# Image transformer inside a fused kernel: scores by image on 32-column tiles, the two halves staggered by a step

**Trace summary.** The page is one execution under the profiler, slowest core; times in us unless marked ns, Lnnn a source line. Parts: engine busy times, 40 slices in busy tenths (PEclk is TensorE's granted clock), DMA queues, the critical chain, the costliest instruction groups (busy, mean ns, idle before and its releaser), DMA issues.

```text
span 2167.5 us, 38818 instructions
## 1 busy us (share of the span) xinstructions
PE 1719.3 (79%) x11340; PEld 1207.4 (56%) x11340; DVE 1229.6 (57%) x2590; ACT 861.9 (40%) x1930; POOL 350.2 (16%) x244
## 2 busy tenths in 40 slices
PE   6995767653447469999999997968888776999998
PEld 5984655542214237777777776547777662333333
DVE  4335454454346425666666664567888663565555
ACT  2233343332220235555555554434444442333433
POOL 0003000000000000000000000004444404566552
PEclk9999677666677558999999999979999857999999
DMA  6643000000000423221221223640000016555551
GB/s 115 107 65 107 0 1 0 0 1 5 0 0 21 104 65 75 52 55 49 55 54 49 55 50 88 221 137 23 19 19 18 12 35 138 114 107 107 110 117 30
DMA packets 189972, 128.91 MB, mean 59 GB/s; under 512 B 90432, under 2 KB 175800, under 8 KB 188408
## 3 DMA queue, kind: packets, MB, share of 16 engines
q1 hardware_dynamic: 189912, 128.17, 25.6%
HBM read 94.29 MB, written 33.56 MB: 59 GB/s over the span
## 4 chain that ended last, share of the span: by engine, by line
PE 61%; DVE 15%; ACT 11%; issue 6%; DMA 4%; SPq 2%; ACTq 0%; POOL 0%; DVEq 0%; POOLq 0%
PE banks L2751 8%; PE banks L480 5%; PE banks L2764 5%; PE banks L1616 4%; PE banks L1632 4%; PE banks L2136 3%; PE banks L1604 3%; PE banks L1628 3%; PE banks L1831 3%; PE banks L1590 2%; ACT jo_q L1675 2%; ACT jo_pr L1684 2%; PE banks L688 2%; PE banks L2149 1%; PE banks L672 1%
## 5 line engine op out<-in xcount | busy, mean ns | idle before, releaser
L2374 POOL TENSOR_TENSOR ca_k<-ca_t 128x290 f32<-128x290 f32 x32 | 25.6, 799 | 1157.0 <-DVE ca_t L2311 1157.0
L2887 POOL TENSOR_TENSOR ex_gz<-ex_z,ex_gate_rows 64x928 f32<-64x928 f32 x80 | 183.2, 2318 | 142.9 <-DMA ex_gate_rows<-gates_d 114.4
L1726 DVE TENSOR_REDUCE jo_max<-banks 116x4 f32<-116x580 f32 x160 | 121.9, 762 | 146.1 <-PE banks L1604 146.1
L2823 ACT ACTIVATE ex_silu<-banks 128x464 f32<-128x464 f32 (+2 forms) x220 | 122.5, 557 | 205.1 <-PE banks L2752 202.1
L2864 DVE TENSOR_TENSOR ex_hid<-banks,ex_silu 128x464 f32<-128x464 f32 x160 | 102.4, 641 | 151.2 <-ACT ex_silu L2823 147.3
L2751 PE MATMUL banks<-ex_z,ex_wup 64*128 64x464 f32 x320 | 157.8, 593 | 11.6 <-issue 11.6
L1632 PEld LDWEIGHTS banks<-jo_v,jo_pt 128*116 128x116 f32 x1280 | 156.8, 183 | 13.2 <-issue 0.3
L2752 PE MATMUL banks<-ex_gz,ex_wup 64*128 64x464 f32 x320 | 157.9, 594 | 0.0
L1632 PE MATMUL banks<-jo_v,jo_pt 128*116 128x65 f32 x1280 | 150.8, 261 | 0.0
L1730 DVE TENSOR_TENSOR jo_sc<-banks,jo_max 116x580 f32<-116x580 f32 x160 | 121.9, 762 | 10.9
L1604 PE MATMUL banks<-jo_x,jo_q 64*116 64x145 f32 x1280 | 122.9, 311 | 1.2 <-ACT jo_q L1675 0.9
(11 more groups left out here) (440 smaller groups left out, 3656.7 us busy)
## 6 DMA issues: line engine op xcount, KB each, us to landing
po_cx<-ctx_d SPq DMA_DIRECT2D x64, 290.0 KB, 4.0
ex_gate_rows<-gates_d SPq DMA_DIRECT2D x20, 928.0 KB, 7.0
ctx_d<-jo_ctx SPq DMA_DIRECT2D x64, 280.0 KB
img<-in_x SPq DMA_DIRECT2D x96, 128.0 KB, 4.1
ex_gate_tail<-gates_d SPq DMA_DIRECT2D x160, 76.1 KB
jo_x<-xt_d SPq DMA_DIRECT2D x128, 36.2 KB, 2.1
ca_z<-zt_d SPq DMA_DIRECT2D x64, 72.5 KB, 2.2
ex_z<-zt_d SPq DMA_DIRECT2D x40, 116.0 KB, 2.6
```

Source lines behind the costliest of these rows:

```text
L2887: pool.tensor_tensor(gz[s][low, 2 * k:2 * k + 2].rearrange("c e (j p) -> c e j p", j=JG), z[s][low].rearrange("c (j p) -> c j p", j=JG).un ...
```

**Starting point.**

| | us |
|---|---|
| Time, median of 3 runs | 2169.42 (2168.44 to 2172.01) |
| Profiled execution: own time / span | 2169.29 / 2167.5 |
| Second layer of the image transformer (255.5 to 332.3) | 76.8 |
| of it busy: PE / DVE / ACT / POOL | 53.25 / 37.82 / 28.01 / 3.35 |
| mean granted TensorE clock in it (1 is full) | 0.68 |
| First norm of a half ends, in layers 1 and 2 (half 1) | 255.4, 332.28 |
| Second norm of a half ends, in layer 1 (half 1) | 310.15 |
| First mixing matmuls of half 1 in layer 2 | 364.34 |
| One bias addition / one scaling of a mean (mean of one) | 0.692 / 0.344 |

**Reference program.**

```python
for i in range(DEPTH):                      # 4 layers
    h = _ln(x, attn_ln_g[i], attn_ln_b[i])
    q, k, v = split(h @ Wqkv[i])            # 4 heads of 64
    a = softmax(einsum('bhqd,bhkd->bhqk', q, k) * scale)
    o = einsum('bhqk,bhkd->bhqd', a, v)
    x = x + o @ Wo[i] + bo[i]
    h = _ln(x, ff_ln_g[i], ff_ln_b[i])
    x = x + gelu(h @ W1[i] + b1[i]) @ W2[i] + b2[i]
```

**Modification.** PE's order becomes: half 0's transposes and projection, half 1's transposes, half 0's scores, half 1's projection, half 1's scores. In the MLP half 0's second matmul comes before half 1's first. The scores of one image are a matmul of 32 stationary columns and 2 x 17 moving ones, on the 32-column tile of that image, so that the four images of a group lie on four tiles and only wanted blocks are formed; maximum and subtraction read them from PSUM. There are four times as many score matmuls. The bias of the output projection is added to `x` before the scores, that of the MLP after the half's second norm. Scaling the sum to a mean and the subtraction become one instruction.

```diff
-            for q in F2:
-                for f in F2:
...
-                    for k in range(4):
-                        g = 4 * q + k
-                        for h2 in range(H // 2):
-                            mm = pe.matmul(ps[:, 4 * f + k, h2 * 136:(h2 + 1) * 136], tT[f][:, h2, 4 * g:4 * g + 4, :].rearrange("c b r -> c (b r)"),
-                                           hT[f][:, :, 4 * g:4 * g + 4, 0:NTOK], start=True, stop=True)
+        def scores(f, i):
...
+            for g in range(G):
+                for h2 in range(H // 2):
+                    for j in range(4):
+                        mm = pe.matmul(ps[32 * j:32 * j + 32, 4 * f + g // 4, g % 4 * 68 + h2 * 34:g % 4 * 68 + h2 * 34 + 34], tT[f][:, h2, 4 * g + j, :],
+                                       hT[f][:, :, 4 * g + j, 0:NTOK], start=True, stop=True)
...
+            turn_attention(0, i)
+            project(0, i)
+            turn_attention(1, i)
+            scores(0, i)
+            project(1, i)
+            scores(1, i)
             for q in F2:
                 for f in F2:
+                    mix(f, q, i)
+            attend(0, i)
+            attend(1, i)
+            turn_mlp(0, i)
+            mlp1(0, i)
+            turn_mlp(1, i)
+            mlp2(0, i)
+            mlp1(1, i)
+            mlp2(1, i)
...
# ScalarE
-                    for j in range(2):
-                        act.activation(sc[f][32 * j:32 * j + 32, 16 * q:16 * q + 16, :].rearrange("p (g h) n -> p g h n", g=4),
-                                       ps[32 * j:32 * j + 32, 4 * f:4 * f + 4, 0:4 * 68].rearrange("p g (h n) -> p g h n", h=4)[:, :, :, NTOK * j:NTOK * j + NTOK],
-                                       ACT.Copy).then_inc(act_s.mark(f"sc{f}{q}{j}"), 1)
+            deviation(0, i)
+            copy_attention(0, i)
+            deviation(1, i)
             act.wait_ge(pe_s.sem, pe_s.at("t_proj0", i))
...
+            copy_attention(1, i)
+            exponential(0, i)
+            exponential(1, i)
...
+            deviation_mlp(0, i)
+            copy_mlp(0, i)
+            deviation_mlp(1, i)
+            gelu(0, i)
+            copy_mlp(1, i)
+            gelu(1, i)
...
# VectorE
-        dve.tensor_scalar(mean[f][:], mean[f][:], 1.0 / C, None, ALU.mult).then_inc(S.mark(f"{k}_mean"), 1)
-        dve.wait_ge(S.sem, S.at(f"{k}_mean", i))
-        dve.tensor_tensor(cent[f][:], X4[f], wide(mean[f]), ALU.subtract).then_inc(S.mark(f"{k}_cent"), 1)
+        dve.scalar_tensor_tensor(out=cent[f][:], in0=wide(mean[f]), scalar=-1.0 / C, in1=X4[f], op0=ALU.mult, op1=ALU.add).then_inc(S.mark(f"{k}_cent"), 1)
...
+        def shift(f, i):
+            src = ps[:, 4 * f:4 * f + 2, 0:16 * NTOK].rearrange("p b (k n) -> p b k n", n=NTOK)
...
+            dve.tensor_reduce(top, src, X, ALU.max).then_inc(S.mark(f"max{f}"), 1)
...
+            dve.tensor_tensor(sc[f][:].rearrange("p (b k) n -> p b k n", b=2), src, top.unsqueeze(3).broadcast_to([128, 2, 16, NTOK]), ALU.subtract
+                              ).then_inc(S.mark(f"minus{f}"), 1)
...
+            add_bias("x_bo", W.bo, 0, i)
+            add_bias("x_bo", W.bo, 1, i)
+            shift(0, i)
             dve.wait_ge(pe_s.sem, pe_s.at("t_proj1", i))
...
             copied.then_inc(S.mark("t1"), 1)
+            probabilities(0, i)
+            shift(1, i)
+            probabilities(1, i)
             for f in F2:
                 dve.wait_ge(pe_s.sem, pe_s.at(f"attended{f}", i))
-                add_rows(("x_attn", "x_bo"), W.bo, f, 4 * f, i)
+                add_rows("x_attn", "x_bo", f, 4 * f, i)
                 norm(dve, S, f, i, act_s.sem, act_s.at(f"std_f{f}", i), 1)
+                add_bias("x_b2_", W.b2, f, i)
```

More of the change, by code:

```diff
@@ L627, in vit_phase @@
     both = lambda *names: [f"{n}{f}" for n in names for f in F2]
[L628 to L631, removed]
+    pe_s = Steps(nc, m.whole, "vit_pe", ["h_turned0", "t_proj0", "h_turned1", "scores0", "t_proj1", "scores1"] + [f"mixed{x}" for x in fq] + both("attended")
+                 + ["f_turned0", "mlp10", "f_turned1", "mlp20", "mlp11", "mlp21"])
+    act_s = Steps(nc, m.whole, "vit_act", ["ha0", "hb0", "t0", "ha1", "hb1"] + both("exp") + [f"u{x}" for x in fq]
+                  + ["std_f0", "hf0", "std_f1", "gelu0", "hf1", "gelu1"])
     act_a = Steps(nc, m.whole, "vit_act_a", both("std"))
-    ln = lambda f: [f"ln{f}_{n}" for n in ("sum", "mean", "cent", "sq", "ss", "recip", "xh")]
+    ln = lambda f: [f"ln{f}_{n}" for n in ("sum", "cent", "sq", "ss", "recip", "xh")]
     dve_a = Steps(nc, m.whole, "vit_dve_a", ln(0) + ln(1))
[L635 to L638, removed]
+    soft = lambda f: [f"{n}{f}" for n in ("rsum", "rrecip", "probs", "probs_t", "diag0_", "diag1_")]
+    dve_s = Steps(nc, m.whole, "vit_dve", both("x_bo") + ["max0", "minus0", "t1"] + soft(0) + ["max1", "minus1"] + soft(1)
+                  + [n for f in F2 for n in [f"x_attn{f}"] + ln(f) + [f"x_b2_{f}"]] + both("x_mlp"))
     pool_s = Steps(nc, m.whole, "vit_pool", ["diag2_0", "diag3_0", "diag2_1", "diag3_1"])
@@ L660, in turn, with project @@
             mm.then_inc(pe_s.mark(f"{step}{f}"), 1)
-        for i in range(DEPTH):
-            for f in F2:
[L665 to L669, removed]
-                for q in F2:
[L671 to L674, removed]
+        def project(f, i):
+            for q in F2:
+                pe.wait_ge(act_s.sem, act_s.at(f"hb{f}" if q else f"ha{f}", i))
+                for k in F2:
+                    mm = pe.matmul(ps[:, 4 * f + 2 * q + k, 0:16 * NTOK], wqk[:, i, 2 * k:2 * k + 2, :].rearrange("c h o -> c (h o)"),
+                                   hT[f][0:C, 0, 16 * q:16 * q + 16, 0:NTOK], start=True, stop=True)
+            mm.then_inc(pe_s.mark(f"t_proj{f}"), 1)
@@ new lines, in scores @@
+        def scores(f, i):
+            if f:
+                pe.wait_ge(dve_s.sem, dve_s.at("t1", i))
+            else:
+                pe.wait_ge(act_s.sem, act_s.at("t0", i))
+            for g in range(G):
[3 more added lines that the diff above has]
+                                       hT[f][:, :, 4 * g + j, 0:NTOK], start=True, stop=True)
+            mm.then_inc(pe_s.mark(f"scores{f}"), 1)
@@ new lines, in mix @@
+        def mix(f, q, i):
+            if q:
+                pe.wait_ge(act_s.sem, act_s.at(f"u{f}0", i))
+            else:
+                pe.wait_ge(dve_s.sem, dve_s.at(f"diag1_{f}", i))
+                pe.wait_ge(pool_s.sem, pool_s.at(f"diag3_{f}", i))
+            for k in range(4):
+                g = 4 * q + k
+                mm = pe.matmul(ps[:, 4 * f + k, 0:H * 4 * NTOK], xh[f][:, g].rearrange("p r c -> p (r c)"),
+                               pd[f][:, g * H:(g + 1) * H].rearrange("p h j r -> p (h j r)"), start=True, stop=True)
+            mm.then_inc(pe_s.mark(f"mixed{f}{q}"), 1)
@@ new lines, in attend, with mlp1 @@
+        def attend(f, i):
+            pe.wait_ge(act_s.sem, act_s.at(f"u{f}1", i))
+            for g in range(G):
+                for k in F2:
+                    mm = pe.matmul(ps[:, 4 * f, g * C:(g + 1) * C], mixed[f][:, k, g].rearrange("c j r -> c (j r)"), wvo[:, i, k, :], start=k == 0, stop=k == 1)
+            mm.then_inc(pe_s.mark(f"attended{f}"), 1)
+        def mlp1(f, i):
+            pe.wait_ge(act_s.sem, act_s.at(f"hf{f}", i))
+            for q in F2:
+                mm = pe.matmul(ps[:, 4 * f + q, 0:16 * NTOK], w1[:, i, :], hT[f][0:C, 0, 16 * q:16 * q + 16, 0:NTOK], start=True, stop=True)
+            mm.then_inc(pe_s.mark(f"mlp1{f}"), 1)
@@ new lines, in mlp2, with turn_attention, turn_mlp @@
+        def mlp2(f, i):
+            pe.wait_ge(act_s.sem, act_s.at(f"gelu{f}", i))
+            for g in range(G):
+                mm = pe.matmul(ps[:, 4 * f + 2, g * C:(g + 1) * C], gl[f][:, 4 * g:4 * g + 4, :].rearrange("c b r -> c (b r)"), w2[:, i, :], start=True, stop=True)
+            mm.then_inc(pe_s.mark(f"mlp2{f}"), 1)
+        def turn_attention(f, i):
+            pe.wait_ge(dve_a.sem, dve_a.at(f"ln{f}_xh", i))
+            turn(f, "h_turned", 2)
+        def turn_mlp(f, i):
+            pe.wait_ge(dve_s.sem, dve_s.at(f"ln{f}_xh", i))
+            turn(f, "f_turned", 1)
@@ L730, in scalar @@
         act.wait_ge(W.landed, 16 * W.LOADS)
[L732 to L735, removed]
         def copy_turned(f, gain, shift, block):
@@ L743, in copy_turned, with deviation, deviation_mlp, copy_attention @@
             return done
-        deviations(0)
+        def deviation(f, i):
+            act.wait_ge(dve_a.sem, dve_a.at(f"ln{f}_ss", i))
+            act.activation(rstd[f][:], ss[f][:], ACT.Sqrt, bias=eps[:], scale=1.0 / C).then_inc(act_a.mark(f"std{f}"), 1)
+        def deviation_mlp(f, i):
+            act.wait_ge(dve_s.sem, dve_s.at(f"ln{f}_ss", i))
+            act.activation(rstd[f][:], ss[f][:], ACT.Sqrt, bias=eps[:], scale=1.0 / C).then_inc(act_s.mark(f"std_f{f}"), 1)
+        def copy_attention(f, i):
+            act.wait_ge(pe_s.sem, pe_s.at(f"h_turned{f}", i))
```

(119 more changed lines are left out.)

7 lines of the change are left out of this document (removed).

**Predicted.** Latency of a chain of engines, no single engine, was taken to bound the image transformer. Gains of 17 us a layer, about 67 over the phase, less some 17 for the lower clock, gave 2119 us, between 2092 and 2146.

**Effect.** Faster: a run takes 2.9% less time than it did.

| | before | after |
|---|---|---|
| Time, median of 4 runs, us | 2170.72 (2168.44 to 2172.7) | 2107.42 (2103.36 to 2114.25) |
| Ratio after / before, 95% interval | | 0.9712 (0.9684 to 0.974) |
| Profiled execution: own time / span, us | 2169.29 / 2167.5 | 2106.68 / 2104.9 |
| Image transformer's output complete at, us | 488.58 | 425.88 |
| Rest of the span behind it, us | 1678.9 | 1679.0 |

A forecast was written before the change was run, and what follows sets the result against it.

The forecast's parts named there:

- three gains: Image transformer: MLP of one half under the other's norm, softmax under projection and scores without copies, shorter norms; about 67 us.
- a deduction of 17 us for TensorE's lower clock: Taken off the gain because the narrow matmuls, and those behind them, may meet the lower clock; some 17 us.
- TensorE, at 53 us busy in a layer of 76.8, does not bound it; latency does.: Image transformer layer: a chain of engines working one after another, 76.8 us with TensorE busy 53 us, bound by no engine.
- the stretch from norm to norm falls from 22.1 us to about 16.6: Second half-layer: each half's MLP runs under the other half's norm, cutting norm end to next norm end from 22.1 us.
- From the norm's end to the last probabilities about 22 us instead of 32.: Attention: half 0's softmax runs under half 1's projection and scores, and the score copies go; 22 us instead of 32.
- 128 narrow matmuls take about 4 us a half.: Scores: taken from 0.26 us for eight on a 32-column tile with 29 moving columns; about 4 us a half.
- One bias addition and two mean steps less: 1.5 us a layer.: Attention norm: a bias addition of 0.7 us and two mean steps of 0.4 us leave it; 1.5 us.
- The feared 0.11 us each: Score stages: cost of each narrow matmul if they don't overlap; the eight stages would then give back 80 us.
- The 2184 us named for narrow matmuls that don't overlap: Whole kernel's end if narrow matmuls cost about 0.11 us each; slower overall was given a chance of 0.03.

**Why the prediction was right, and which term of it was off.**

The forecast was 2119 us, between 2092 and 2146, by a sum of 67 us in three gains less a deduction of 17 us for TensorE's lower clock. Measured: 2107.42 us.

**The main cause: the scores on four tiles, read from PSUM, at about 37 us, and the stagger of the two halves at about 16 us.** These are differences to 0.9712 x 2173.5 = 2110.9 us, the changed kernel beside the 2173.5 us that the kernel before took in the runs made for this comparison. With the wide scores and their copies put back, and the stagger kept, the kernel took 2148.39 us (0.9889 of before, against 0.9712 with the whole change). With the stagger undone and the narrow scores kept it took 2127.38 us (0.9787). In the traces the image transformer ended 35.2 and 17.0 us later. How much of the 37 us is quicker matmuls and how much the missing copies and the missing second round, no run separates: with the same narrow matmuls slowed to 5.2 to 5.4 us a half by taking one tile after the other, and no copies, the kernel took 2125.86 us, 15 us more than with the tiles in turn.

- *"TensorE, at 53 us busy in a layer of 76.8, does not bound it; latency does."* Right. TensorE is busy 20 us less, and 63 us went.
- *"Half 0's MLP runs under half 1's norm; the stretch from norm to norm falls from 22.1 us to about 16.6."* Right in kind, 17.6 us measured. With the stagger undone it is 20.3. At most 0.7 us of the missing microsecond, by an estimate from the trace, is the transpose of half 1 ahead of half 0's second MLP matmul: it takes 1.91 us at a granted clock of 0.50, where half 0's took 1.07 us at 1.00, and the matmul behind it starts 0.7 us after its input is ready. The steps added up to 16.6 are not on record, so the rest stays open.
- *"From the norm's end to the last probabilities about 22 us instead of 32."* Measured 20.5. Of the 11.5 us, the wide scores alone bring back 10.4 (30.9). The undone stagger alone brings back 5.1 (25.6), of which up to 1.5 us is an idle time of TensorE that other layers don't show.
- *"128 narrow matmuls take about 4 us a half."* Mis-sized by a factor of two: 1.8 to 2.0 us, 15 ns for each of 128 instructions, and that at the lower clock; 1.31 us where the clock was kept at 1.00. The sum took the 0.26 us of eight such instructions in another phase sixteen times over. One of these lasts 0.19 us by itself in the trace, so most of the 0.26 us is the length of the last one, which a row of 128 pays once. That the four tiles work at once is shown: the same matmuls ordered tile by tile took 5.2 to 5.4 us a half, at a granted clock that was no lower. The feared 0.11 us each did not come even then. The Trainium skill, on its page "TensorEngine Tiling (Array Packing)", section "Key Properties", says that different tiles can execute their weight loads and matmuls in parallel; this pair of runs agrees, at 15 against 40 ns an instruction.
- *"One bias addition and two mean steps less: 1.5 us a layer."* Too large beside the stagger. With both put back a layer took 0.5 us more and the kernel 2108.8 us, not told apart from the changed one. Without the stagger the term holds: there both halves' norms follow each other on VectorE, and the stretch from norm to norm, in which no scores are formed, fell from 22.1 to 20.3 us by the biases and the mean alone. With the stagger it grew by only 0.7 us when both were put back, and that came back before the next probabilities, because half 0's steps on TensorE come first. The price of a mean step was misread as well: the 0.344 us used is a mean over 17 that one of 2.70 us pulls up; in the layers it takes 0.17 us.
- *"Take off 17 us, because the narrow matmuls, and those behind them, may meet the lower clock."* **This term was furthest off**, in its size and its place. The narrow matmuls did run at the lower clock (0.50 and 0.63 on average) and still took half of what the sum gave them. The loss came further on, at the mixing behind half 1's probabilities: its granted clock is 0.50 for 5.7 us, which is the 1.2 GHz level, after waits of 3.0 and 2.7 us on TensorE, and from there to the output projection a layer takes 1.6 to 2.5 us more than before, 8.6 us in four layers. With extra matmuls in those two waits the mixing ran at 1.00 and was 9.7 us quicker over the four layers, the layer took 58.0 us instead of 61.3 and the image transformer ended 11 us earlier, so that cost is the clock's. The Trainium skill, on its page "TensorE: Matmul & The Clock Gate", Part 1, says that the throttled state is the default and that activity releases it; the trace agrees, with 0.50 behind the waits and 1.00 where they were filled.

So the number came out 12 us too high in this way. Before the deduction the terms give 40 us over four layers from the norm to the probabilities and 28 us elsewhere. Measured were 45.5 us and 17.2 us, and the 8.6 us of the slow mixing are most of what is missing in the second. Together they leave 5 us to take off, where 17 were taken off. The mechanism was right; that the time lies well within the range is partly the width of the range and partly luck, these errors of opposite sign. The 2184 us named for narrow matmuls that don't overlap comes out, at 2182, only without the deduction.

Why do the two gains overlap? The stagger without narrow scores brought 25 us, the narrow scores without the stagger 46, both 63. By the times this difference of 9 us is not clear of the intervals; in the traces it is 10.5 us (27.5 and 45.7 against 62.7). Both single kernels hold the moved biases and the fused mean, so that gain is counted twice: in the stretches where no scores are formed the kernel without the stagger gained 7.5 us over the four layers from norm to norm and 5.6 us from the probabilities to the second norm, and at the end of the very first norm the two were ahead by 3.6 and 2.0 us, the whole change by 2.3. Together that is more than the overlap; from the norm to the probabilities both parts together brought more than their sum (45.5 us against 29.0 and 10.2). The slow mixing does not explain it: it comes with the stagger whether the scores are wide (8.6 to 9.0 us to the output projection) or narrow (8.6 to 9.0), and is absent without it (6.4 to 7.0). Why the two help each other between norm and probabilities stays open.

**What to carry to other kernels.**

In a chain of short steps over two independent halves, look for the engine that waits for both halves before the first is used; offsetting them by a step hides one half's work under the other's, but new waits can take a part of it back: here about 16 us were left, with 9 us lost in the mixing behind the new waits. Forming only the wanted blocks, on separate column tiles in turn and in the place where the next engine can read them, can be worth more than the matmuls it multiplies: here four times as many matmuls, and 37 us less. After such a change read the granted clock again where TensorE now waits: a matmul that ran at full clock before may run at the lower one behind a new gap. Price a row of short matmuls by the time from start to start, not by that of a few with the length of the last one in it, and a step by its rows in the layers, not by a mean that one outlier pulls up.

**What the runs showed of the hardware that was not expected.**

- 128 float32 instructions of 32 stationary and 34 moving columns over four tiles took 2.04 us at a granted clock of 0.50, 1.84 us at 0.63, and 1.31 us (10 ns each) at 1.00 for half 1 in the kernel with the extra matmuls; on one tile at a time 5.15 us at 0.73 and 5.42 us at 0.68.
- Matmuls that compute nothing useful made the kernel no slower (2102.41 us) and the phase 11 us shorter: the mixing's instructions went from about 495 to 260 ns for half 0.
- The phases that no edit touches took 1678.8 to 1687.6 us in the profiled executions of the seven kernels. Differences of a few microseconds between edits have to be read inside the phase.
